# The causal convolution of a Mamba input stage: from VectorE to TensorE, with diagonals of the taps

## The chip, the cores and the metric

The kernel runs on one core of one Trainium2 chip. The metric is the device time of one execution in microseconds (us). A profile of one execution lists every instruction of the five engines with its start and duration.

## The reference

The kernel computes two transformer-like layers on an input of 4 x 1024 tokens with 256 features, each sublayer behind a layer norm and added to its input. The first sublayer is a Mamba block, and only its input stage matters here:

```
xz = layernorm(x) @ in_proj_w          # 256 -> 1024: halves x and z, 512 channels each
acc[t, d] = sum over k in 0..3 of conv_w[d, k] * xpad[t + k, d]     # three zeros ahead of each sequence
x = silu(acc + conv_b)
dt_low, B, C = split(x @ x_proj_w)     # 64, 16 and 16 columns
dt = softplus(dt_low @ dt_proj_w + dt_bias)
```

A scan over time with 16 states per channel follows, gated with silu(z) and projected back to 256 features. Behind it come a top-2 mixture of experts, an attention layer with 16 heads and a mixture in which each expert chooses its tokens.

## The kernel before

The stages run one after the other, and each ends when all its engines are done. The input stage is `norm_front` (line 109). It works on 8 chunks of 512 tokens (`CH`); a sequence is two chunks (`HB`). Channels lie on the 128 partitions, so the 512 channels are 4 tiles (`MT`), and a tile of a chunk is 128x512 in fp32, which is one PSUM bank.

The stage is a pipeline of 10 steps, written out by hand in program order for every engine; the engines meet at semaphores. In step q the chunk q is at its head (projection, convolution, silu), chunk q - 1 at its middle (`x_proj`, line 286, and `dt_proj`, line 294) and chunk q - 2 at its tail (softplus and the product dt times x).

- TensorE in step q: four x tiles of chunk q (`in_proj`, line 275, two matmuls each), `x_proj` of chunk q - 1, the transposes of the normalised rows of chunk q + 1 (`turn_rows`, line 262, in two pairs), z tiles 0 and 1, `dt_proj` of chunk q - 1, z tiles 2 and 3. `PLACES` (line 167) is the list of all uses of the shared banks in this order. Banks 0 to 2 (`NIN`) are dealt out round robin along it, and `bank_free` (line 248) makes TensorE wait until the earlier user of a bank has been read. Bank 3 (`CBANK`) belongs to the convolution, banks 4 to 7 to `dt_proj`.
- ScalarE: copies the x tiles from PSUM into `xpad` (`copy_x`, line 351), the tail's Exp between the first and the second of them, `copy_xd`, half of the transposed rows (`copy_turned`, line 347), the tail's four Ln (`logs`), silu of z tiles 0 and 1, silu of the convolved tiles 0 and 1 (`silu_conv`, line 359), Abs of the four dt tiles, then silu of z and of the convolved tiles 2 and 3. Its function tables are loaded on a change of function: Exp, Ln and Silu, once each per step.
- VectorE: `convolve` (line 486) is four instructions per tile. The first multiplies with tap 0 and adds the bias, the next two add a tap each in PSUM bank 3, the last adds its tap and writes `conv` in SBUF. Tile 0 comes first in a step, then the softplus terms of chunk q - 2 (`softplus_terms`, line 505), the other half of the transposed rows, tiles 1 to 3, and the split of B and C into bf16 parts (`split_bc`, line 523).
- GpSimd normalises rows two chunks ahead (`normalise`, line 584; chunk 0 is done by VectorE and ScalarE) and forms dt and dt times x of chunk q - 2.
- SyncE issues all loads and stores (line 185 on): x of chunks 0 and 1, the identity, `w_in`, x of chunks 2 and 3, then `loads` (x_proj, dt_proj, taps and bias), the other chunks of x, the scan's weights, and in each step the stores of results to memory, from where the scan reads them.

```
for tap in range(NTAP):          # convolve, on VectorE, cut
    if tap == 0: dve.tensor_scalar(acc, src, taps[:, m, 0:1], cbias[:, m:m + 1], ALU.mult, ALU.add)
    else: dve.scalar_tensor_tensor(out=..., in0=src, scalar=taps[:, m, tap:tap + 1], in1=acc, op0=ALU.mult, op1=ALU.add)
```

Of the kernel before, what the change touches and what calls it, by code (L numbers as in the profile page):

```python
# [14 lines left out]
P = 128  # L15
# [58 lines left out]
def front_weights(n, g):  # L74
# [5 lines left out]
    w_in_loads = Loads(n, "front_w_in", [(w_in[:, :, :], g["w_in"].rearrange("(k p) n -> p k n", p=P))])  # L80
    loads = Loads(n, "front", [(w_x[:, :, 0:NBC], g["w_x"][:, RANK:XD].rearrange("(m p) n -> p m n", p=P)),
                               (w_x[:, :, NBC:XD], g["w_x"][:, 0:RANK].rearrange("(m p) n -> p m n", p=P)),
                               (w_dt[NBC:XD, :], g["w_dt"]),
                               (w_dt[XD:XD + 1, :], g["dt_bias"].rearrange("(o d) -> o d", o=1)),
                               (taps[:, :, :], g["conv_w"].rearrange("(m p) k -> p m k", p=P)),
                               (cbias[:, :], g["conv_b"].rearrange("(m p) -> p m", p=P))])
    return w_in, w_x, w_dt, taps, cbias, w_in_loads, loads
# [21 lines left out]
def norm_front(nc, g, load_from, bc_parts, dram, weights, for_scan, early):  # L109
    with ExitStack() as ctx:  # L110
        n = Names(nc, ctx, "front")
        PS, X, ident = g["PS"], g["X"], g["ident"]
        w_in, w_x, w_dt, taps, cbias, w_in_loads, loads = weights
# [12 lines left out]
        conv = n.sb("conv", [P, MT, CH])  # L126
# [13 lines left out]
        x_copied, conv_step, silu_x = n.sem("x_copied"), n.sem("conv_step"), n.sem("silu_x")  # L140
# [14 lines left out]
        NIN, CBANK, DTBANK = 3, 3, 4  # L155
# [12 lines left out]
        for q in range(NCH + 1):  # L168
            PLACES += [("x", q, m) for m in range(MT) if head(q)]
            PLACES += [("xd", q - 1, 0)] if mid(q) else []  # L170
            PLACES += [("t", q + 1, pair) for pair in range(2) if head(q + 1)]
            PLACES += [("z", q, m) for m in range(MT) if head(q)]
# [12 lines left out]
        def _(sp):  # L185
# [7 lines left out]
            if not g["ident_loaded"]:  # L193
                g["ident_loaded"] = True
                sp.dma_start(ident[:, :], g["c_ident"]).then_inc(g["ident_in"], 16)
            w_in_loads.start(sp)
# [48 lines left out]
        def _(pe):  # L245
            pe.wait_ge(g["ident_in"], 16)

            def bank_free(kind, q, m):

                i = PLACES.index((kind, q, m))  # L250
                if i >= NIN:
# [3 lines left out]
                    elif was == "z":  # L255
                        pe.wait_ge(z_done, MT * pq + pm + 1)
                    elif was == "t":
# [27 lines left out]

            def x_proj(c):
# [18 lines left out]
            for q in STEPS:  # L305
                if head(q):
                    for m in range(MT):
                        in_proj("x", q, m)
                if mid(q):
                    if q == 1:  # L310
                        loads.wait(pe)
                        pe.wait_ge(made, 4)
                    x_proj(q - 1)
                if head(q + 1):
                    for pair in range(2):
                        turn_rows(q + 1, pair)
                if head(q):
                    for m in range(2):
                        in_proj("z", q, m)
                if mid(q):  # L320
# [6 lines left out]
            for i in range(TPB):  # L327
                mm = pe.matmul(PS[:, CBANK, i * NBC:(i + 1) * NBC], bc_parts[:, i * P:(i + 1) * P], early.turn[:, :],
# [3045 lines left out]
```

## Time and profile before

| | |
|---|---|
| time, median of 3 runs | 2522.69 us (2521.80 to 2523.89) |
| span of the profiled execution, first to last instruction | 2519.8 us |
| the profiled execution's own time | not listed beside its span; the median of the runs stands 2.9 us above the span |
| busy share of the span: TensorE matmul, weight load, VectorE, ScalarE, GpSimd | 89%, 52%, 70%, 53%, 55% |
| input stage, until the scan's first load is issued | 230.35 us |
| mean granted clock of TensorE | 0.948 of full speed |

In a row of the profile, L282 is line 282 of the kernel; PE is TensorE's matmuls, PEld its weight loads, DVE VectorE, ACT ScalarE, POOL GpSimd, SP SyncE. Matmuls overlap: the recorded duration of one reaches into the next. The clock is a share of 2.4 GHz; TensorE is granted 1.00 of it or 0.50, and a number between is a mean over a stretch.

### The profile page before, as it was taken

Reading aid. Unit: us, or ns where it says so; the run is one execution under the profiler, and the core shown is the slowest. Engines: PE = TensorE matmul, PEld = TensorE weight load, DVE = VectorE, ACT = ScalarE, POOL = GpSimd, SP = SyncE. Lnnn points to the kernel's source line nnn. Section 1 sums busy time; section 2 is a strip of 40 time slices with the busy share of each in tenths; the row PEclk is TensorE's granted clock in tenths of the full one; section 3 lists DMA queues with packets and bytes.
Section 4 is the critical chain, followed back from the end, with each engine's and each line's share of the span. In section 5 each row is a group of like instructions: output and inputs, shape, how many; then the busy total and the mean of one; then the engine's idle time right before and its main releaser. Section 6 shows DMA issues by size and latency. Waiting matters only on the chain. (4 is left out here: it accounts for less than half of the span.)

```text
span 2519.8 us, 34697 instructions
## 1 busy us (share of the span) xinstructions
PE 2231.9 (89%) x11166; PEld 1307.0 (52%) x11167; DVE 1775.4 (70%) x2696; ACT 1327.1 (53%) x2550; POOL 1379.7 (55%) x1040
## 2 busy tenths in 40 slices
PE   8894888988988989499995699999998569999998
PEld 3342444544544545399993434434444336666666
DVE  7998999999999999655556888989895751111100
ACT  5777887787787786322223536666665211111110
POOL 1545999899899896277765413333333123334332
PEclk9997999999999999699997879999999779999999
DMA  5457346025025022644447623333321603333322
GB/s 167 151 188 252 101 141 200 17 84 200 18 84 201 17 67 68 212 72 71 72 62 161 132 54 80 74 78 69 78 53 57 202 27 83 69 70 71 74 51 26
DMA packets 160819, 248.95 MB, mean 99 GB/s; under 512 B 33233, under 2 KB 105745, under 8 KB 160530
## 3 DMA queue, kind: packets, MB, share of 16 engines
q1 hardware_dynamic: 131394, 208.02, 27.0%
q0 software_dynamic: 29280, 39.11, 9.5%
q8 instruction: 77, 1.26, 0.2%
q14 instruction: 68, 0.56, 0.1%
HBM read 161.08 MB, written 90.57 MB: 100 GB/s over the span
## 5 line engine op out<-in xcount | busy, mean ns | idle before, releaser
L1266 POOL TENSOR_TENSOR scan_hC<-scan_h,scan_c_all 128x1024 f32<-128x1024 f32 x256 | 612.4, 2416 | 65.6 <-DVE scan_h L1121 64.6
L1121 DVE TENSOR_TENSOR_SCAN scan_h<-scan_dA,banks 128x1024 f32<-128x1024 f32 x224 | 504.6, 2275 | 21.9 <-ACT scan_dA L1043 13.3
L896 PE MATMUL banks<-scan_hC,all_ident 128*128 128x512 f32 x1024 | 486.5, 599 | 26.4 <-DVE scan_xc L1128 26.4
L2397 ACT ACTIVATE attn_pt<-banks 128x1024 f32<-128x1024 f32 (+3 forms) x384 | 290.9, 811 | 169.3 <-PE banks L2345 167.4
L1036 ACT ACTIVATE scan_scaled<-mamba_duT,mamba_bT 128x128 f32<-128x128 f32 x1024 | 311.9, 387 | 21.9 <-PE banks L873 21.5
L2288 POOL TENSOR_SCALAR_AFFINE_SELECT attn_pt<-attn_pt 128x256 f32<-128x256 f32 x256 | 102.6, 407 | 330.0 <-ACT attn_pt L2397 326.5
L896 PEld LDWEIGHTS banks<-scan_hC,all_ident 128*128 128x128 f32 x1024 | 185.1, 191 | 179.4 <-issue 129.2
L3133 DVE TENSOR_TENSOR ffn_y<-banks,ffn_gates 128x512 f32<-128x512 f32 x31 | 21.5, 692 | 328.5 <-PE banks L2872 321.7
L3184 POOL DMA_INDIRECT out<-ffn_y,ffn_ids x64 | 105.3, 1645 | 268.5 <-DVE ffn_y L3133 257.3
L2419 DVE TENSOR_REDUCE attn_m_lo<-banks 128x1 f32<-128x512 f32 (+3 forms) x368 | 225.2, 655 | 27.8 <-PE banks L2310 21.9
L2310 PE MATMUL banks<-attn_K,attn_Q 96*128 96x512 bf16 (+3 forms) x768 | 233.1, 341 | 6.6 <-DVE attn_mask L2409 6.0
L2856 PE MATMUL banks<-ffn_xgT,ffn_w 128*128 128x512 f32 x512 | 229.5, 600 | 0.8 <-ACT ffn_xgT L2925 0.8
L2872 PE MATMUL banks<-ffn_w,ffn_hT 128*128 128x256 f32 x1024 | 228.6, 380 | 0.0
L2872 PEld LDWEIGHTS banks<-ffn_w,ffn_hT 128*128 128x128 f32 x1024 | 191.9, 190 | 28.5 <-issue 4.3
L2345 PE MATMUL banks<-attn_Q,attn_K 99*128 99x512 bf16 (+3 forms) x768 | 183.1, 327 | 1.4 <-ACT attn_pt L2397 1.1
L2932 ACT ACTIVATE ffn_hT<-banks 128x1024 f32<-128x1024 f32 x64 | 65.5, 1023 | 211.1 <-PE banks L2856 206.2
L873 PEld LDWEIGHTS banks<-all_ident,scan_scaled 128*128 128x128 f32 x1024 | 117.9, 144 | 104.4 <-DVE scan_h L1121 74.4
L2361 PE MATMUL banks<-attn_pt,attn_v_all 128*32 128x512 f32 (+3 forms) x1536 | 163.6, 498 | 0.8 <-POOL attn_pt L2288 0.6
L873 PE MATMUL banks<-all_ident,scan_scaled 128*128 128x128 f32 x1024 | 141.0, 282 | 18.6 <-DVE scan_h L1121 17.2
L2310 PEld LDWEIGHTS banks<-attn_K,attn_Q 96*128 96x128 bf16 x768 | 73.0, 98 | 162.1 <-DVE attn_m_lo L2419 68.2
L1043 ACT ACTIVATE scan_dA<-mamba_dt,mamba_a_neg 128x1024 f32<-128x1024 f32 x112 | 127.2, 1144 | 53.9 <-DVE scan_h L1121 46.4
L2856 PEld LDWEIGHTS banks<-ffn_xgT,ffn_w 128*128 128x128 f32 x512 | 96.2, 192 | 107.8 <-issue 107.1
(350 smaller groups left out, 3830.1 us busy)
## 6 DMA issues: line engine op xcount, KB each, us to landing
scan_c_all<-scratch_bc SPq DMA_DIRECT2D x64, 512.0 KB, 5.5
ffn_w<-in_e_w SPq DMA_DIRECT2D x16, 1024.0 KB, 5.3
attn_Q<-scratch_q SPq DMA_DIRECT2D x96, 128.0 KB, 4.0
scratch_x<-front_xc SPq DMA_DIRECT2D x8, 1024.0 KB, 5.7
scratch_z<-front_zs SPq DMA_DIRECT2D x8, 1024.0 KB, 7.6
scan_xc<-scratch_x SPq DMA_DIRECT2D x16, 512.0 KB, 3.7
scan_zs<-scratch_z SPq DMA_DIRECT2D x16, 512.0 KB, 4.6
scratch_o<-attn_ot SPq DMA_DIRECT2D x16, 512.0 KB
```

The costliest lines, as they stand in the source:

```text
L873: mm = pe.transpose(PS[:, (s % 2) * HALVES + half, i * P:(i + 1) * P], scaled[:, half * TPB // HALVES + i, :], ident[:, :])
L896: mm = pe.matmul(PS[:, YB + i, :], ident[:, :], hC[:, u % NHC, i * BANK:(i + 1) * BANK], start=s == 0, stop=s == NST - 1, skip_group_check ...
L1036: op = act.activation(scaled[:, t, :], duT[:, t, :], ACT.Copy, scale=bT[:, t, i:i + 1])
L1121: dve.tensor_tensor_scan(h[:, u % NH, :], decay, drive, 0.0, ALU.mult, ALU.add).then_inc(scanned, 1)
L1266: pool.tensor_tensor(hC[:, u % NHC, :], h[:, u % NH, :], c_all[:, s, :], ALU.mult).then_inc(hC_done, 1)
L2310: mm = pe.matmul(PS[:, k % NSB, at:at + width], Q[0:KR, kv, j0 + z, tile * P:(tile + 1) * P], K[0:KR, kv, k0:k0 + width], start=True, stop ...
L2345: mm = pe.matmul(PS[:, ST + 2 * pair + z, 0:BANK - lo], K[:, kv, kb * P:(kb + 1) * P], Q[:, kv, 2 * pair + z, h * BANK + lo:(h + 1) * BANK ...
L2361: mm = pe.matmul(PS[j * VW:(j + 1) * VW, OB, lo:BANK], v_all[:, b * KB + kb, kv, :], pt[:, (NSTEP * w + x) % 4, j, 0:BANK - lo], start=kb ...
L2397: act.activation(pt[:, at % 4, 2 * pair:2 * pair + 2, 0:width], PS[:, ST + 2 * pair:ST + 2 * pair + 2, 0:width], ACT.Exp, scale=HD ** -0.5 ...
L2419: dve.tensor_reduce(dst, PS[:, k % NSB, 0:nj * width].rearrange("p (j x) -> p j x", j=nj), AX, ALU.max).then_inc(piece_read, 1)
L2856: mm = pe.matmul(PS[:, HB + (hp % 2) * 2 + i, :], w1[:, s, k, (2 * hp + i) * P:(2 * hp + i + 1) * P], xgT[:, pr, k, :], start=k == 0, stop ...
L2872: mm = pe.matmul(PS[:, XB if by_half and hf else YB + z, hf * DM:(hf + 1) * DM], hT[:, pr, c, j * P:(j + 1) * P], w2[:, s, c, :], start=c ...
```

## The change

The convolution leaves VectorE. GpSimd multiplies the identity with each channel tile's four taps, which gives 16 diagonal matrices of 128x128 (`tap_diag`). TensorE multiplies each with the shifted `xpad` and sums the four in a PSUM bank. ScalarE's silu then reads that bank and adds the bias, in place of reading `conv` from SBUF. The bank is one of the round robin, which now has four banks; the convolved tiles are places `k` in the list, two ahead of the transposes and two behind z tile 1. ScalarE does its silu of the convolved tiles ahead of those of z. The taps and the bias get a load of their own, issued ahead of `w_in`. VectorE copies its half of the transposed rows in one place in every step.

```diff
@@ -78,13 +78,13 @@
     taps = n.sb("taps", [P, MT, NTAP])
     cbias = n.sb("cbias", [P, MT])
     w_in_loads = Loads(n, "front_w_in", [(w_in[:, :, :], g["w_in"].rearrange("(k p) n -> p k n", p=P))])
+    taps_loads = Loads(n, "front_taps", [(taps[:, :, :], g["conv_w"].rearrange("(m p) k -> p m k", p=P)),
+                                         (cbias[:, :], g["conv_b"].rearrange("(m p) -> p m", p=P))])
     loads = Loads(n, "front", [(w_x[:, :, 0:NBC], g["w_x"][:, RANK:XD].rearrange("(m p) n -> p m n", p=P)),
                                (w_x[:, :, NBC:XD], g["w_x"][:, 0:RANK].rearrange("(m p) n -> p m n", p=P)),
                                (w_dt[NBC:XD, :], g["w_dt"]),
-                               (w_dt[XD:XD + 1, :], g["dt_bias"].rearrange("(o d) -> o d", o=1)),
-                               (taps[:, :, :], g["conv_w"].rearrange("(m p) k -> p m k", p=P)),
-                               (cbias[:, :], g["conv_b"].rearrange("(m p) -> p m", p=P))])
-    return w_in, w_x, w_dt, taps, cbias, w_in_loads, loads
+                               (w_dt[XD:XD + 1, :], g["dt_bias"].rearrange("(o d) -> o d", o=1))])
+    return w_in, w_x, w_dt, taps, cbias, w_in_loads, taps_loads, loads


 SCAN_POOL, SCAN_ACT = (4, 12), (1, 3, 5, 7, 9, 11, 13, 15)
...
@@ -123,7 +123,7 @@
         xnT = n.sb("xnT", [P, 2, KC, CH])
         XS = 4
         xpad = n.sb("xpad", [P, MT, NTAP - 1 + SEQ])
-        conv = n.sb("conv", [P, MT, CH])
+        tap_diag = n.sb("tap_diag", [P, MT, NTAP, P])
         xc = n.sb("xc", [P, XS, MT, CH])
         zs = n.sb("zs", [P, 2, MT, CH])
         xd = n.sb("xd", [XD + 1, 2, CH])
...
@@ -152,7 +153,7 @@
         t_psum, t_act, t_dve = n.sem("t_psum"), n.sem("t_act"), n.sem("t_dve")
         last_dt, last_du = n.sem("last_dt"), n.sem("last_du")
         block = ctx.enter_context(nc.Block())
-        NIN, CBANK, DTBANK = 3, 3, 4
+        NIN, DTBANK = 4, 4

         def head(q):
             return q < NCH
@@ -168,8 +169,11 @@
         for q in range(NCH + 1):
             PLACES += [("x", q, m) for m in range(MT) if head(q)]
             PLACES += [("xd", q - 1, 0)] if mid(q) else []
+            PLACES += [("k", q, m) for m in range(2) if head(q)]
             PLACES += [("t", q + 1, pair) for pair in range(2) if head(q + 1)]
-            PLACES += [("z", q, m) for m in range(MT) if head(q)]
+            PLACES += [("z", q, m) for m in range(2) if head(q)]
+            PLACES += [("k", q, m) for m in range(2, MT) if head(q)]
+            PLACES += [("z", q, m) for m in range(2, MT) if head(q)]

         def bank_of(kind, q, m):

@@ -193,6 +197,7 @@
             if not g["ident_loaded"]:
                 g["ident_loaded"] = True
                 sp.dma_start(ident[:, :], g["c_ident"]).then_inc(g["ident_in"], 16)
+            taps_loads.start(sp)
             w_in_loads.start(sp)
             load_x(2)
             load_x(3)
@@ -254,6 +259,8 @@
                         pe.wait_ge(x_copied, MT * pq + pm + 1)
                     elif was == "z":
                         pe.wait_ge(z_done, MT * pq + pm + 1)
+                    elif was == "k":
+                        pe.wait_ge(silu_x, MT * pq + pm + 1)
                     elif was == "t":
                         pe.wait_ge(t_dve if pm else t_act, pq + 1)
                     else:
@@ -283,6 +290,15 @@
                                    xnT[:, q % 2, k, :], start=k == 0, stop=k == KC - 1)
                 mm.then_inc(in_psum, 1)

+            def convolve(q, m):
+                h = q % HB
+                bank_free("k", q, m)
+                pe.wait_ge(x_copied, MT * q + m + 1)
+                for tap in range(NTAP):
+                    mm = pe.matmul(PS[:, bank_of("k", q, m), :], tap_diag[:, m, tap, :],
+                                   xpad[:, m, h * CH + tap:h * CH + tap + CH], start=tap == 0, stop=tap == NTAP - 1)
+                mm.then_inc(conv_psum, 1)
+
             def x_proj(c):
                 pe.wait_ge(silu_x, MT * (c + 1))
                 bank_free("xd", c, 0)
@@ -306,17 +322,24 @@
                 if head(q):
                     for m in range(MT):
                         in_proj("x", q, m)
+                if q == 0:
+                    pe.wait_ge(made, 4)
+                    pe.wait_ge(taps_made, MT * NTAP)
                 if mid(q):
                     if q == 1:
                         loads.wait(pe)
-                        pe.wait_ge(made, 4)
                     x_proj(q - 1)
+                if head(q):
+                    for m in range(2):
+                        convolve(q, m)
                 if head(q + 1):
                     for pair in range(2):
                         turn_rows(q + 1, pair)
                 if head(q):
                     for m in range(2):
                         in_proj("z", q, m)
+                    for m in range(2, MT):
+                        convolve(q, m)
                 if mid(q):
                     dt_proj(q - 1)
                 if head(q):
@@ -325,7 +348,7 @@
             pe.wait_ge(early.pick_made, 1)
             pe.wait_ge(silu_x, MT * NCH)
             for i in range(TPB):
-                mm = pe.matmul(PS[:, CBANK, i * NBC:(i + 1) * NBC], bc_parts[:, i * P:(i + 1) * P], early.turn[:, :],
+                mm = pe.matmul(PS[:, 3, i * NBC:(i + 1) * NBC], bc_parts[:, i * P:(i + 1) * P], early.turn[:, :],
                                start=True, stop=True)
             mm.then_inc(early.bT_psum, 1)
             pe.wait_ge(early.dt_in, 32)
@@ -352,16 +375,17 @@
                 act.wait_ge(in_psum, 2 * MT * q + m + 1)
                 h = q % HB
                 if q >= HB:
-                    act.wait_ge(conv_step, NTAP * (MT * (q - 1 if h == 0 else q - HB) + m + 1))
+                    act.wait_ge(conv_psum, MT * (q - 1 if h == 0 else q - HB) + m + 1)
                 act.activation(xpad[:, m, NTAP - 1 + h * CH:NTAP - 1 + (h + 1) * CH], PS[:, bank_of("x", q, m), :],
                                ACT.Copy).then_inc(x_copied, 1)

             def silu_conv(q, m):
-                act.wait_ge(conv_step, NTAP * (MT * q + m + 1))
+                act.wait_ge(conv_psum, MT * q + m + 1)
                 if m == 0 and q >= XS:
                     act.wait_ge(out_x[q % XS], 16 * (q // XS))
                     act.wait_ge(du_done, MT * (q - XS + 1))
-                act.activation(xc[:, q % XS, m, :], conv[:, m, :], ACT.Silu).then_inc(silu_x, 1)
+                act.activation(xc[:, q % XS, m, :], PS[:, bank_of("k", q, m), :], ACT.Silu,
+                               bias=cbias[:, m:m + 1]).then_inc(silu_x, 1)

             def silu_z(q, m):
                 act.wait_ge(in_psum, 2 * MT * q + MT + m + 1)
@@ -385,6 +409,7 @@
             std(1)
             copy_turned(0)
             act.wait_ge(made, 4)
+            taps_loads.wait(act)
             def exps(c):
                 act.wait_ge(dt_abs, MT * (c + 1))
                 act.activation(u[:, :, :], u[:, :, :], ACT.Exp, scale=-1.0).then_inc(exp_done, 1)
@@ -417,9 +442,9 @@
                     logs(q - 2)
                 if head(q):
                     for m in range(2):
+                        silu_conv(q, m)
+                    for m in range(2):
                         silu_z(q, m)
-                    for m in range(2):
-                        silu_conv(q, m)
                 if mid(q):
                     c = q - 1
                     if c:
@@ -430,11 +455,12 @@
                         act.activation(u[:, m, :], PS[:, DTBANK + m, :], ACT.Abs).then_inc(dt_abs, 1)
                 if head(q):
                     for m in range(2, MT):
+                        silu_conv(q, m)
+                    for m in range(2, MT):
                         silu_z(q, m)
-                        silu_conv(q, m)
             act.wait_ge(early.bT_psum, 1)
             for i, state in enumerate(SCAN_ACT):
-                op = act.activation(early.bT[:, :, i], PS[:, CBANK, 0:TPB * NBC].rearrange("p (i r) -> p i r", i=TPB)[:, :, state],
+                op = act.activation(early.bT[:, :, i], PS[:, 3, 0:TPB * NBC].rearrange("p (i r) -> p i r", i=TPB)[:, :, state],
                                     ACT.Copy)
             op.then_inc(early.bT_made, 1)
             for half in range(HALVES):
@@ -483,25 +509,6 @@
                 dve.wait_ge(t_psum, 2 * c + 2)
                 dve.tensor_copy(turned(c, 1), bank_of_turn(c, 1)).then_inc(t_dve, 1)

-            def convolve(q, m):
-                h = q % HB
-                acc = PS[:, CBANK, :]
-                for tap in range(NTAP):
-                    src = xpad[:, m, h * CH + tap:h * CH + tap + CH]
-                    if tap == 0:
-                        dve.wait_ge(x_copied, MT * q + m + 1)
-                        if q or m:
-                            dve.wait_ge(conv_step, NTAP * (MT * q + m))
-                        dve.tensor_scalar(acc, src, taps[:, m, 0:1], cbias[:, m:m + 1],
-                                          ALU.mult, ALU.add).then_inc(conv_step, 1)
-                    else:
-                        dve.wait_ge(conv_step, NTAP * (MT * q + m) + tap)
-                        if tap == NTAP - 1 and q:
-                            dve.wait_ge(silu_x, MT * (q - 1) + m + 1)
-                        dve.scalar_tensor_tensor(out=conv[:, m, :] if tap == NTAP - 1 else acc, in0=src,
-                                                 scalar=taps[:, m, tap:tap + 1], in1=acc, op0=ALU.mult,
-                                                 op1=ALU.add).then_inc(conv_step, 1)
-
             def softplus_terms(c):

                 dve.wait_ge(exp_done, c + 1)
@@ -543,19 +550,12 @@
             copy_turned(0)
             loads.wait(dve)
             for q in STEPS:
-                if head(q):
-                    convolve(q, 0)
                 if q == NCH + 1:
                     split_bc(NCH - 1)
                 if tail(q):
                     softplus_terms(q - 2)
-                    if head(q + 1):
-                        copy_turned(q + 1)
-                if head(q):
-                    for m in range(1, MT):
-                        convolve(q, m)
-                        if m == 1 and head(q + 1) and not tail(q):
-                            copy_turned(q + 1)
+                if head(q + 1):
+                    copy_turned(q + 1)
                 if q + 2 < len(GROUPS):
                     chain(q + 2)
                 if q == NCH // 2:
@@ -591,6 +591,12 @@
                     pool.tensor_scalar(xn[:, c % 2, i, :], X[:, tile, :], rstd[:, tile:tile + 1], nmr[:, tile:tile + 1],
                                        ALU.mult, ALU.add).then_inc(norm_pool, 1)

+            pool.wait_ge(g["ident_in"], 16)
+            taps_loads.wait(pool)
+            for m in range(MT):
+                for tap in range(NTAP):
+                    pool.tensor_scalar(tap_diag[:, m, tap, :], ident[:, :], taps[:, m, tap:tap + 1], None, ALU.mult
+                                       ).then_inc(taps_made, 1)
             normalise(1)
             for q in STEPS:
                 if head(q + 2):
```

## Rows read from the trace of the kernel before

**Rows 1.** Windows: busy us of PE, PEld, DVE, ACT, POOL; clock; DMA.
```profile
12.00:193.00 181.00, 170.35 (x424) 75.18 (x424) 163.51 (x265) 125.38 (x190) 73.17 (x74) 0.98 0.45 161
```

**Rows 2.** Groups by line, to 231 us: busy us, mean ns, idle before.
```profile
L282 PE MATMUL banks<-front_xnT,mamba_w_in 128*128 128x512 f32 x256 | 114.6, 601 | 1.5 <-DVE front_xnT L484 1.5
L501 DVE SCALAR_TENSOR_TENSOR banks<-front_xpad,mamba_taps,banks 128x512 f32<-128x512 f32 x64 | 48.4, 756 | 2.3
...
L495 DVE TENSOR_SCALAR banks<-front_xpad,mamba_taps,mamba_cbias 128x512 f32<-128x512 f32 x32 | 25.9, 809 | 6.2 <-ACT front_xpad L356 4.5
L501 DVE SCALAR_TENSOR_TENSOR front_conv<-front_xpad,mamba_taps,banks 128x512 f32<-128x512 f32 x32 | 23.9, 748 | 1.1
```

**Rows 3.** TensorE's timeline, steps 0 and 4: start us, us, operation, idle before.
```profile
12.02 8.67 PE L282 MATMUL banks<-front_xnT,mamba_w_in 128*128 128x512 f32 x16 [1.51 <-DVE front_xnT L484]
20.52 1.04 PE L271 MATMUL banks<-all_ident,front_xn 128*128 128x128 f32 x8
21.40 13.98 PE L282 MATMUL banks<-front_xnT,mamba_w_in 128*128 128x512 f32 x32
35.21 3.60 PE L290 MATMUL banks<-front_xc,mamba_w_x 128*96 128x512 f32 x8
...
114.22 1.04 PE L271 MATMUL banks<-all_ident,front_xn 128*128 128x128 f32 x8
```

**Rows 4.** ScalarE's timeline in step 4, from copy_turned to the first silu.
```profile
114.91 0.58 ACT L349 ACTIVATE front_xnT<-banks 128x512 f32<-128x512 f32 x1
115.51 1.28 ACT L398 ACT_TABLE_LOAD   x1
116.81 2.19 ACT L398 ACTIVATE front_lw<-front_w 128x512 f32<-128x512 f32 x4
119.01 1.28 ACT L370 ACT_TABLE_LOAD   x1
120.31 1.09 ACT L370 ACTIVATE front_zs<-banks 128x512 f32<-128x512 f32 x2
```

**Rows 5.** Groups by line, 0 to 231 us: activations without and with bias.
```profile
L370 ACT ACTIVATE front_zs<-banks 128x512 f32<-128x512 f32 x32 | 18.7, 602 | 6.7 <-PE banks L282 6.6
...
L383 ACT ACTIVATE front_xn<-all_X,front_nmr,front_rstd 128x256 f32<-128x256 f32 x2 | 1.1, 592 | 0.4 <-DVE front_nmr L479 0.4
```

**Rows 6.** TensorE's timeline behind three idle stretches, then a window's busy and clock.
```profile
71.83 6.04 PE L299 MATMUL banks<-front_xd,mamba_w_dt 97*128 97x512 f32 x8 [5.85 <-DVE front_less L520]
...
196.14 5.32 PE L290 MATMUL banks<-front_xc,mamba_w_x 128*96 128x512 f32 x8 [3.09 <-ACT front_xc L364]
203.70 3.67 PE L299 MATMUL banks<-front_xd,mamba_w_dt 97*128 97x512 f32 x8 [2.24 <-DVE front_less L520]
...
72.00:76.00 4.00, 4.00 (x5) 0.50 0.00 0
```

**Rows 7.** Issues at the start, w_in's landing, and GpSimd's row instruction (ns min/median/max).
```profile
2.40 0.43 SPq L52 DMA_DIRECT2D mamba_w_in<-in_w_in  x1
10.04 0.88 SPq L52 DMA_DIRECT2D mamba_cbias<-in_conv_b  x1
...
mamba_w_in<-in_w_in SPq DMA_DIRECT2D x1, 1024.0 KB, 6.7
...
L591 POOL TENSOR_SCALAR front_xn<-all_X,front_rstd,front_nmr x28: 549/556/979, 11.4 to 129.0; 128x256 f32<-128x256 f32 x28
```

**Rows 8.** ScalarE's timeline at the last silu, and the scan's first load.
```profile
193.11 0.64 ACT L370 ACTIVATE front_zs<-banks 128x512 f32<-128x512 f32 x1
...
196.11 1.28 ACT L390 ACT_TABLE_LOAD   x1
...
230.35 0.34 SPq L790 DMA_DIRECT2D scan_b_all<-scratch_bc  x1
```

**Rows 9.** Last stage: a window as in rows 1, and TensorE's timeline.
```profile
2050.00:2250.00 200.00, 200.00 (x817) 128.81 (x816) 29.17 (x48) 39.86 (x45) 68.48 (x52) 1.00 0.29 66
...
2063.16 13.98 PE L2856 MATMUL banks<-ffn_xgT,ffn_w 128*128 128x512 f32 x32
```

More of the change, by code:

```diff
@@ L112, in norm_front @@
         PS, X, ident = g["PS"], g["X"], g["ident"]
-        w_in, w_x, w_dt, taps, cbias, w_in_loads, loads = weights
+        w_in, w_x, w_dt, taps, cbias, w_in_loads, taps_loads, loads = weights
         rows_of, a_neg, _, _, scan_loads = for_scan
@@ L139, in norm_front @@
         in_psum = n.sem("in_psum")
-        x_copied, conv_step, silu_x = n.sem("x_copied"), n.sem("conv_step"), n.sem("silu_x")
+        x_copied, conv_psum, silu_x = n.sem("x_copied"), n.sem("conv_psum"), n.sem("silu_x")
+        taps_made = n.sem("taps_made")
         xd_psum, xd_copied, bc_dve = (n.sem(x) for x in ("xd_psum", "xd_copied", "bc_dve"))
```

## The prediction

> **What bounds the kernel now.** I read the page's busy shares first (TensorE highest, VectorE next; the table above), then the stretch of the stage that the change touches, then its groups of instructions, then TensorE's and ScalarE's instructions in order of time. The shares are a mean over several stages; the input stage runs its eight chunks between 12 and 193 us and its tail to 231. In those 181 us TensorE shows 170.35 us of work and VectorE 163.51 [rows 1]: two engines side by side, both near full. What VectorE would give up is 64 + 32 + 32 convolution instructions, 48.4 + 25.9 + 23.9 = 98.2 us [rows 2]. What TensorE has to spare is the question. One fp32 matmul of 512 columns leaves two records (L282: 256 records for 8 chunks x 8 tiles x 2 halves = 128 matmuls) [rows 2]. A record's mean of 601 ns overlaps the next one, so its price is the spacing: 32 records go from 21.40 to 35.21 us, 0.43 each [rows 3]. A step (one chunk's x and z projections, the earlier chunk's two small projections, the next chunk's transposes, 20.52 to 21.40) is 16 + 16 + 8 + 8 records and 0.88 us: 6.88 + 6.88 + 3.44 + 3.44 + 0.88 = 21.5 us. Eight of these are 172 of the 181 us, so TensorE is full by its spacing too, not only by its busy row.
>
> **The change part by part.** *Taps on TensorE.* Four taps x 4 tiles x 8 chunks = 128 matmuls of 128x512 fp32, the form of L282, so 256 records x 0.43 = 110.1 us, 13.76 per step. A step becomes 35.28 us. No row shows a moving operand that begins at an odd offset; the nearest are VectorE's taps, where offsets 1 and 2 (756 ns) cost what offset 3 costs (748) [rows 2], so I add nothing.
>
> *VectorE.* It keeps about 65 of its 163 us in the stretch. Nothing of the 98.2 comes back, since nothing in the new step waits for it last: its softplus terms follow Exp early in the step and are needed by dt_proj some 25 us later.
>
> *A new wait on TensorE.* Four banks turn in the order of PLACES: x0 to x3, xd, k0, k1, t0, t1, z0, z1, k2, k3, z2, z3. So z0 takes k0's bank and waits until ScalarE's silu has read it. On ScalarE that silu stands behind copy_turned and, from step 2 on, behind two table loads and four Ln. In the step at 114 us the copy starts 0.69 us after the transposes do; the Ln load comes 0.60 after it, the Ln 1.30 later, the Silu load 2.20 later, the first silu 1.30 later [rows 3, 4]. ScalarE is idle ahead of all this and can't go ahead, since copy_turned waits for the transposes, which now stand behind k0 and k1. The silu itself gains a bias per partition and reads PSUM: without bias it took 602 ns on 512 columns; an activation with a scale and a bias per partition took 592 on 256 [rows 5]; I take 0.71, between 0.6 and 0.9. TensorE follows ScalarE by 0.05 us (196.14 behind the silu that ended by 196.11) [rows 6, 8]. So z0 starts 0.69 + 0.60 + 1.30 + 2.20 + 1.30 + 0.71 + 0.05 = 6.85 us after t0; the transposes fill 0.88 of it, and TensorE stands for 5.97. Behind z0 in its queue are z1, k2, k3, dt_proj, z2, z3 and the next x: everything. In steps 0 and 1 there is no Ln: 0.69 + 0.60 + 1.30 + 0.71 + 0.05 - 0.88 = 2.47. Step 7 turns no rows, so z0 takes x3's bank without a wait. Other banks come free in time: k2 and k3 need the copies of t0 and t1; the next x0 and x1 need the silu of k2 and k3, which ScalarE finishes within some 2 us of dt_proj's end, while z2 and z3 still run for 3.44.
>
> *TensorE's clock behind that wait.* Behind 5.85 us of idling the granted clock was 0.50, and eight records took 6.04 us; behind 3.09 us, 5.32; behind 2.24 us, 3.67, close to eight spacings [rows 6]. So a wait of 5.97 us costs 1.7 to 2.4 more (nothing, if the clock should hold); I take 2.1. One of 2.47 costs nothing (at most 1.7).
>
> *Start.* Two small loads move ahead of w_in, and of all that SP issues behind it there. The longer one's issue took 0.88 us, so w_in goes out at most 1.8 later than 2.40 and lands 6.7 behind that, at 10.9 [rows 7]; TensorE's first projection starts at 12.02 behind the copy of the turned rows [rows 3]. The cover is 1.1 us; if the small packets take more than that from the big load, the start slips, by 2 us at most I estimate. GpSimd makes 16 diagonals of 128x128 before normalise(1). An instruction twice as wide takes 556 ns, the longest of its kind 979 [rows 7]; from half of 556 to 979 that is 4.4 to 15.7 us, and I take 556: 8.9 us, from about 10 (identity and taps landed) to 19. TensorE wants the diagonals at 20.5 and the rows of chunk 1 at 27. I take nothing; the upper end is 5 us. ScalarE's new wait for the bias ends before its first copy.
>
> *Sum.* Step 0: x to 20.52 as before, then 6.88 (k0, k1) + 0.88 + 2.47 + 3.44 + 6.88 + 3.44, to 44.5. Step 1: 35.28 + 2.47, to 82.3. Steps 2 to 6: (35.28 + 5.97 + 2.1) x 5 = 216.8, to 299.0. Step 7: 35.28 - 0.88, to 333.4. The tail: before, the last Exp load but one, at 196.11, stands behind the last conv silu, and the scan's first load is issued at 230.35; the last z silu began at 193.11 for 0.64 [rows 8]. After, that load follows the last z silu directly, at 333.4 + 0.2 + 0.64 = 334.3. What is behind it (Exp, VectorE's terms, GpSimd's products, the stores) is as before, 34.24 us, so the scan begins at 368.5 instead of 230.35: **+138.1 us**. Nothing later is touched. The profiled span is 2519.8, so 2657.9; the median of the runs stands 2.9 above that span, so 2522.69 + 138.1 = **2660.8**.
>
> **A rule weighed.** The rows give 0.43 us a record, 0.86 a matmul. The Trainium skill (TensorE: Matmul & The Clock Gate, section Back-to-back issue gap) has a sustained stream of 512-column matmuls go at about 131 ns each, and its page FP8 and Floating Point Precision (TensorE Precision Notes) says that true fp32 makes 4 passes. By these a matmul is an estimated 0.52 us, and the 320 matmuls of the stage after the change take 107 us less than by the rows: +31, or 2553. No row here shows that pace.
>
> **Rivals.** (1) *The wait stays, the clock holds.* Minus 5 x 2.1: 2650. For it: the clock fell behind only two of the three idle stretches; against: those two are the ones of 3 us or more [rows 6].
> (2) *z0 doesn't wait,* because ScalarE gets to the silu sooner: minus 5 x 8.07 and 2 x 2.47, 45.3: 2615. For it: ScalarE is busy only 125.38 of 181 us [rows 1]; against: the order of its instructions is fixed, and from 114.91 to the silu they stand back to back [rows 4].
> (3) *The start is late:* slow diagonals and w_in behind the small loads, plus 5 to 7; with a fallen clock in steps 0 and 1 as well, plus 3.4: 2666 to 2671. For it: GpSimd's longest 979 ns; against: from about 10 to 20.5 us there are 10.5 us for 8.9.
> (4) *Not slower: VectorE holds TensorE back.* 0.43 us could be a pace forced on TensorE by VectorE, which touches a PSUM bank in all 128 convolution instructions; without them every record of the stage would run faster. The stage has 384 + 256 = 640 such records, all on the path after the change, so it breaks even where a record falls to 0.43 - 138.1 / 640 = 0.21 us, half. Against: in the last stage VectorE is busy 29.17 of 200 us, and 32 records take 13.98 us, the very value of 21.40 [rows 3, 9].
> (5) *The taps are hidden* (no change): TensorE would need 13.76 us of room in a step; it has 181 / 8 - 21.5 = 1.1.
>
> **How the numbers follow.** Forecast 0.62, (1) 0.15, (2) 0.09, (3) 0.10, the skill's pace 0.01, (4) 0.02, (5) 0.01. Waits of half the length would give 2638. The range 2634 to 2675 holds the forecast, (1), (3) and a half of (2) and leaves the rest out. A change of 0.2% (5 us) is about what a measurement can tell here: faster 0.02, within it 0.01, slower 0.97.
>
> **What would show it.** The scan's first load near 368 us; a new group of 256 records on TensorE with a spacing of 0.43; the conv silu at 0.7 us; VectorE near 65 us in the stage; z0's first record of steps 2 to 6 behind some 6 us of idling that ends with the conv silu, then about 2 us lost at clock 0.50; 2.5 us of idling in steps 0 and 1; none ahead of k0 in step 0. The prediction is wrong if TensorE's records come faster, if z0 doesn't wait, or if steps 2 to 6 are not near 43.4 us.

## The result and the profile after

The changed kernel takes **2661.99 us** (median of 4 runs, 2660.5 to 2662.83), the kernel before 2522.76 (median of 4, 2521.8 to 2523.89): a ratio of **1.0555, 95% interval 1.054 to 1.057**, or 139.2 us more. The profiled execution took 2661.34 us, with a span of 2659.6 (before: 2519.8).

The page's first part, each engine's busy time, share of the span and instructions:

```profile
span 2659.6 us, 35071 instructions
PE 2353.1 (88%) x11422; PEld 1359.7 (51%) x11423; DVE 1688.1 (63%) x2568; ACT 1335.2 (50%) x2550; POOL 1394.2 (52%) x1056
```

TensorE has 256 instructions and 121 us more than before, VectorE 128 and 87 us less. The whole difference lies in the input stage. Its eight chunks, columns as in [rows 1]:

```profile
12.00:334.00 322.00, 288.10 (x673) 127.29 (x674) 84.99 (x146) 131.83 (x188) 84.52 (x85) 0.95 0.27 96
```

Where [rows 1] had 181 us with TensorE and VectorE both near full, there are now 322, in which VectorE is busy for a quarter and TensorE idle for 34 us. The stage's groups (answering [rows 2] and [rows 5]):

```profile
L289 PE MATMUL banks<-front_xnT,mamba_w_in 128*128 128x512 f32 x256 | 128.8, 661 | 35.4 <-ACT front_xc L387 33.3 <-DVE front_xnT L510 2.1
L298 PE MATMUL banks<-front_xpad,front_tap_diag 128*128 128x512 f32 x256 | 112.5, 592 | 0.0
L387 ACT ACTIVATE front_xc<-banks,mamba_cbias 128x512 f32<-128x512 f32 x32 | 20.4, 685 | 6.5 <-PE banks L298 6.4
L598 POOL TENSOR_SCALAR front_tap_diag<-all_ident,mamba_taps 128x128 f32<-128x128 f32 x16 | 9.5, 614 | 6.7 <-DMA mamba_cbias<-in_conv_b 6.7
```

The second line is the change: 256 records that were not there. The first is what it brings with it: the projections now stand idle for 33.3 us, and the wait ends with ScalarE's convolution silu. TensorE in order of time, steps 0, 2, 3 and 7 (answering [rows 3]):

```profile
12.64 10.10 PE L289 MATMUL banks<-front_xnT,mamba_w_in 128*128 128x512 f32 x16 [2.15 <-DVE front_xnT L510]
22.58 7.03 PE L298 MATMUL banks<-front_xpad,front_tap_diag 128*128 128x512 f32 x16
29.45 1.04 PE L278 MATMUL banks<-all_ident,front_xn 128*128 128x128 f32 x8
32.74 3.70 PE L289 MATMUL banks<-front_xnT,mamba_w_in 128*128 128x512 f32 x8 [2.25 <-ACT front_xc L387]
...
101.48 1.03 PE L278 MATMUL banks<-all_ident,front_xn 128*128 128x128 f32 x8
108.27 6.66 PE L289 MATMUL banks<-front_xnT,mamba_w_in 128*128 128x512 f32 x8 [5.75 <-ACT front_xc L387]
...
152.46 6.75 PE L289 MATMUL banks<-front_xnT,mamba_w_in 128*128 128x512 f32 x8 [5.75 <-ACT front_xc L387]
...
320.01 3.60 PE L289 MATMUL banks<-front_xnT,mamba_w_in 128*128 128x512 f32 x8
```

Sixteen tap records go from 22.58 to 29.45, 0.43 us each, the spacing of [rows 3]. In steps 2 to 6 the z projection waits for 5.75 us, and the same 8 records that take 3.60 in step 7 take 5.1 to 6.75 behind that. ScalarE during the wait of step 2 (answering [rows 4]):

```profile
102.12 0.60 ACT L372 ACTIVATE front_xnT<-banks 128x512 f32<-128x512 f32 x1 [6.71 <-PE banks L278]
102.73 1.28 ACT L423 ACT_TABLE_LOAD   x1
104.03 2.19 ACT L423 ACTIVATE front_lw<-front_w 128x512 f32<-128x512 f32 x4
106.23 1.28 ACT L387 ACT_TABLE_LOAD   x1
107.53 1.26 ACT L387 ACTIVATE front_xc<-banks,mamba_cbias 128x512 f32<-128x512 f32 x2
```

ScalarE idles for 6.71 us, until the transposes are there; then copy, load, four Ln, load, and only then the silu that frees z0's bank. The first z record follows at 108.27. TensorE's clock around it (a window's busy times, then the clock, as in [rows 6]):

```profile
110.00:112.00 2.00, 2.00 (x4) 0.83 (x3) 0.00 (x0) 0.00 (x0) 2.00 (x2) 0.50 0.06 23
112.00:114.00 2.00, 2.00 (x4) 0.86 (x3) 0.00 (x0) 0.60 (x1) 2.00 (x3) 0.50 1.03 385
114.00:116.00 2.00, 2.00 (x5) 0.76 (x4) 0.00 (x0) 0.60 (x1) 2.00 (x3) 0.94 0.31 117
```

After the 5.75 us without work the granted clock is 0.50, the lower of its two levels (1.2 GHz), and near 1 again from 114 on. The end of the stage (answering [rows 8]): the last Exp load but one, and the scan's first load, which before stood at 230.35.

```profile
337.99 1.28 ACT L415 ACT_TABLE_LOAD   x1
...
371.77 0.34 SPq L796 DMA_DIRECT2D scan_b_all<-scratch_bc  x1
```

So the scan starts 141.4 us later; the span is 139.8 longer.

### The profile page after: what moved, and what is told of

Same layout as the page of the kernel before. It is cut to its first block and busy times, and to the rows that moved or that the text cites. A ratio compares the mean times of both kernels' runs of the same rounds, so it can differ in the third digit from the quotient of the medians.

```text
span 2659.6 us, 35071 instructions
## 1 busy us (share of the span) xinstructions
PE 2353.1 (88%) x11422; PEld 1359.7 (51%) x11423; DVE 1688.1 (63%) x2568; ACT 1335.2 (50%) x2550; POOL 1394.2 (52%) x1056
## 5 line engine op out<-in xcount | busy, mean ns | idle before, releaser
L289 PE MATMUL banks<-front_xnT,mamba_w_in 128*128 128x512 f32 x256 | 128.8, 661 | 35.4 <-ACT front_xc L387 33.3
```

## The experiments

Three prices were to be told apart: the 256 records themselves, the wait for z0 with its clock loss, and the freed VectorE, which could have given something back. Each run stands against runs of the kernel before on its own chip (2520 to 2521 us there), so ratios are compared; 0.01 of ratio is 25.2 us. Where a trace is compared, it is by the start of the scan's first load.

### Half of the taps

Taps 2 and 3 are left out, so this kernel computes a convolution of two taps.

```
-                for tap in range(NTAP):
+                for tap in range(2):
                     mm = pe.matmul(..., start=tap == 0,
-                                   stop=tap == NTAP - 1)
+                                   stop=tap == 1)
```

> The changed kernel with two of the four taps on TensorE (taps 2 and 3 are left out of the sum). Theory: 128 records fewer at 0.43 us, all on the path, the wait at z0 as before since it is counted from the transposes: 2662 - 55 = 2607, between 2600 and 2613. Rival (a good part of the taps lies beside ScalarE's work, and the waits would only grow by what the taps lose): less than 30 us faster, 2632 or more.

Measured: 2605.59 us, ratio 1.0337 (1.032 to 1.0355), so 0.0218 or 55 us below the changed kernel. Group of the taps:

```profile
L298 PE MATMUL banks<-front_xpad,front_tap_diag 128*128 128x512 f32 x128 | 57.6, 592 | 0.0
```

128 records fewer are worth 128 x 0.43 = 55.0 us, and the trace gives that back (the scan's first load at 315.75 instead of 371.77, 56.0). The wait for z0 stays at 5.75 in steps 2 to 6, since ScalarE's order has not changed. Four taps cost 110 us by this.

### The same taps from bf16

```
-    xpad = n.sb("xpad", [P, MT, NTAP - 1 + SEQ])
+    xpad = n.sb("xpad", [P, MT, NTAP - 1 + SEQ], BF16)
-    tap_diag = n.sb("tap_diag", [P, MT, NTAP, P])
+    tap_diag = n.sb("tap_diag", [P, MT, NTAP, P], BF16)
```

> The changed kernel with xpad and the diagonals in bf16 (the convolution is then computed from rounded x and taps); all else is fp32. Theory: a tap leaves one record in place of two, and a record of 512 bf16 columns takes half of 0.43 us, so the taps cost 128 x 0.215 = 27.5 in place of 110 us; the wait at z0 stays: 2662 - 82 = 2580, between 2570 and 2595. It remains slower than before by 57. Rival (the tap is paced by its weight load and not by its columns): one record of 0.43, 2662 - 55 = 2607.

Measured: 2581.24 us, ratio 1.0242 (1.0224 to 1.0259), 79 us below the changed kernel. The group, and TensorE in step 3, the taps of k0 and k1 and the transposes behind them:

```profile
L298 PE MATMUL banks<-front_xpad,front_tap_diag 128*128 128x512 bf16 x128 | 30.3, 379 | 1.0 <-ACT front_xc L387 1.0
...
108.24 1.89 PE L298 MATMUL banks<-front_xpad,front_tap_diag 128*128 128x512 bf16 x8
109.97 1.04 PE L278 MATMUL banks<-all_ident,front_xn 128*128 128x128 f32 x8
```

One record per matmul instead of two, and 8 of them in 1.73 us, 0.216 each: a tap costs a quarter of what it costs in fp32. 128 x (0.86 - 0.216) = 82.4 us; the trace shows 80.7 (scan's first load at 291.06). The Trainium skill (TensorE: Matmul & The Clock Gate, Back-to-back issue gap) gives 216 ns for an isolated 512-column matmul and about 131 for a sustained stream. This stream runs at the first figure, and this trace does not show the second.

Together the two runs say what the step of the sum "256 records x 0.43" said: the stage pays for the records one by one, with no room beside them.

### The silu ahead of the copy

On ScalarE the Ln of the earlier chunk and the two silus of k0 and k1 go ahead of the copy of the turned rows.

```
-                if head(q + 1):
-                    copy_turned(q + 1)
                 if tail(q):
                     logs(q - 2)
                 if head(q):
                     for m in range(2):
                         silu_conv(q, m)
+                if head(q + 1):
+                    copy_turned(q + 1)
+                if head(q):
                     for m in range(2):
                         silu_z(q, m)
```

> The changed kernel with ScalarE's order turned: the four Ln and the silu of convolved tiles 0 and 1 stand ahead of copy_turned, so that k0's bank is free when TensorE gets to z0. Theory (TensorE bounds the stage; on top of its records it loses the waits at z0, 5 x 5.75 + 2 x 2.25 = 33 us in the trace of after, and 12.9 us of low clock behind them): steps 3 to 6 lose the whole wait and the clock loss, 4 x 8.2; step 2, where the softplus terms come late, keeps about half, so some 5; steps 0 and 1 lose 2.25 each. 2662 - 43 = 2619, between 2612 and 2630, and the records behind the transposes at 0.43 us. Rival (the stage is paced by ScalarE's chain of Ln, silu and Abs, which is as long in any order): the wait comes back elsewhere in the step, at k0 or at the next x0, and the time stays within 10 us of 2662.

Measured: 2615.25 us, ratio 1.0372 (1.0355 to 1.0389), 46 us below the changed kernel; the trace shows 46.9. The projections' group, z0 of step 3, and the scan's first load:

```profile
L289 PE MATMUL banks<-front_xnT,mamba_w_in 128*128 128x512 f32 x256 | 115.0, 602 | 2.8 <-DVE front_xnT L511 2.1 <-ACT front_xc L387 0.7
...
132.74 3.60 PE L289 MATMUL banks<-front_xnT,mamba_w_in 128*128 128x512 f32 x8
...
324.87 0.34 SPq L797 DMA_DIRECT2D scan_b_all<-scratch_bc  x1
```

33.3 us of waiting are 0.7 now, and z0's 8 records take 3.60 again: 32.6 of wait and some 13 of clock, 45.5, are what came back. This kernel is still 95 us slower than the kernel before: the wait was a third of the loss, and made by the order of ScalarE's instructions alone.

### The wait filled

To part wait and clock, six fp32 matmuls of 512 columns into a bank that nobody needs then are put where TensorE waits, in steps 2 to 6; they add work and no result.

```
+                if tail(q) and head(q + 1):
+                    pe.wait_ge(less_done, MT * (q - 1))
+                    for _ in range(6):
+                        pe.matmul(PS[:, DTBANK, :], ident[:, :],
+                                  xnT[:, q % 2, 0, :], start=True, stop=True)
                 if head(q):
                     for m in range(2):
                         in_proj("z", q, m)
```

> The changed kernel with 6 fp32 matmuls (12 records, 5.2 us, into a bank of dt_proj that is free then, overwritten later) put into the wait at z0 in steps 2 to 6. Nothing else is changed. Theory (the eight z records behind the wait are slow because TensorE idled and its granted clock fell): z0 and z1 take 3.6 us again, 12.9 us in all are won, 2662 - 13 = 2649, between 2645 and 2653, and the granted clock stays at 1.00 over the steps. Rival (these records are slow because their operands or bank come late): nothing is won, 2661 to 2665.

Measured: 2645.35 us, ratio 1.0492 (1.0475 to 1.051), 16 us below the changed kernel; the trace shows 11.5 for its one execution. TensorE in step 3, the stage's window and the scan's first load:

```profile
144.06 5.32 PE L341 MATMUL banks<-front_xnT,all_ident 128*128 128x512 f32 x12
149.97 3.70 PE L289 MATMUL banks<-front_xnT,mamba_w_in 128*128 128x512 f32 x8 [0.60 <-ACT front_xc L391]
...
12.00:324.00 312.00, 303.03 (x738) 134.26 (x739) 85.25 (x147) 133.85 (x192) 84.78 (x85) 1.00 0.28 99
...
360.23 0.34 SPq L800 DMA_DIRECT2D scan_b_all<-scratch_bc  x1
```

Sixty useless records make the kernel faster, since z0's 8 records take 3.70 us instead of 6.75 and the clock stays at 1.00 over the stage. That is the second term of the wait by itself: 11.5 us by the trace, 12.9 by the records of the changed kernel (below).

### The kernel before, with half of VectorE's taps

If VectorE had been the engine that set the pace of the kernel before, its freed time would be worth something, and the change would have had a gain to set against its costs. Here the kernel before leaves out two of VectorE's four taps (taps 2 and 3 by the edit; 64 instructions, 48 us).

```
-                for tap in range(NTAP):
+                for tap in range(2):
...
-    dve.scalar_tensor_tensor(out=conv[:, m, :] if tap == NTAP - 1 else acc, ...
+    dve.scalar_tensor_tensor(out=conv[:, m, :] if tap == 1 else acc, ...
```

> The kernel before with two of the four taps on VectorE (taps 1 and 2 are left out of the sum): 64 instructions of 756 ns less, 48.4 us of VectorE's time in the stage. It measures what VectorE's time is worth there. Theory (TensorE is as full as VectorE, 21.5 us of records in a step of 22.6): at most the 9 us by which the eight steps exceed TensorE's records, and the 3.1 us by which x_proj of the last chunk waits for the last convolution: 2522.7 - 5 to - 14, about 2512. Rival (VectorE alone holds the stage, and the change took 98 us off the engine that matters): about 40 us or more, 2482 or less.

Measured: 2512.07 us against 2520.97, ratio 0.9963 (0.9949 to 0.9977). The stage's window:

```profile
12.00:185.00 173.00, 167.66 (x418) 75.01 (x419) 138.40 (x206) 123.23 (x185) 75.80 (x72) 0.98 0.47 165
```

Instructions of 48 us taken off VectorE give 8.9 us (7.2 by the trace, the scan's first load at 223.16); TensorE is then busy 167.66 of 173 us. VectorE's own busy time fell by only 25 us, from 163.51, since others of its instructions grew (the first product of split_bc from 761 to 1416 ns). TensorE had been the bound nearly all along: the first 48 us of taps are worth 9, and only 5 us of room are left in the stage for the other 50.

### Tap 3 on ScalarE instead

A lighter move from the kernel before: ScalarE makes tap 3 and the bias in one activation out of the x bank, and VectorE adds three taps to it.

```
+                act.activation(conv[:, m, :], PS[:, bank_of("x", q, m), :],
+                               ACT.Identity, scale=taps[:, m, NTAP - 1:NTAP],
+                               bias=cbias[:, m:m + 1]).then_inc(tap3_done, 1)
                 act.activation(xpad[...], ...)
...
-                for tap in range(NTAP):
+                for tap in range(NTAP - 1):
+                    # tap 0 adds conv, the others acc
```

> The kernel before with one tap moved to ScalarE in place of all to TensorE: an activation from the x tile's bank multiplies with tap 3 and adds the bias, VectorE adds the three other taps. VectorE loses 32 x 0.81 = 26 us, ScalarE gains 32 x 0.75 = 24 on 125 of 181. Theory (TensorE has 21.5 us of records in a step of 22.6): a few us won at most, 2515 to 2523, as ScalarE's copies of x come 0.75 us later each. Rival (VectorE alone holds the stage): some 20 us won, 2503 or less. Slower by more than 5 us would say that ScalarE's order sets the pace.

Measured: 2522.41 us against 2520.97, ratio 1.0006 (0.9997 to 1.0015): no change in the total, where a gain was thought possible. The group and the window:

```profile
L362 ACT ACTIVATE front_conv<-banks,mamba_cbias,mamba_taps 128x512 f32<-128x512 f32 x32 | 24.9, 777 | 9.8 <-PE banks L284 9.8
...
12.00:193.00 181.00, 166.82 (x412) 73.52 (x413) 151.90 (x231) 141.09 (x212) 78.58 (x69) 0.97 0.45 157
```

VectorE gives up 12 us and not the 26 expected: among others its first tap, which now reads a second tile from SBUF, takes 1.0 us instead of 0.81. ScalarE has 24.9 us of new activations, each ahead of a copy that TensorE waits for. By the trace the stage even ends later, with the scan's first load at 234.68 instead of 230.35. No gain fits a TensorE with 1 us of room in a step; what took back the rest is not shown.

### Why the start is later

The first tap record is at 22.58, where the transposes of the kernel before stood at 20.52 [rows 3]: 2 us late, of which the prediction had none. Two causes were thought of: the loads of taps and bias, now ahead of w_in, and GpSimd's diagonals. The first alone, in the kernel before (the two loads start ahead of w_in's; VectorE waits for them as well):

```
+            taps_loads.start(sp)
             w_in_loads.start(sp)
...
             loads.wait(dve)
+            taps_loads.wait(dve)
```

> The kernel before with nothing but the loads of taps and bias moved ahead of w_in. Theory (the 2 us by which the changed kernel's first x tiles ended later, 22.58 against 20.52, come from these two loads, in the way of x of chunk 1): TensorE's first projection starts near 12.6 in place of 12.02 and its first transposes of chunk 1 near 22.5. Rival (GpSimd's diagonals or ScalarE's added wait make it): 12.0 and 20.5 as before. The time moves by 2 us at most, which only the trace can tell.

Measured: 2524.35 us in one run beside a median of 2520.97, and a start like that of the kernel before:

```profile
11.93 8.58 PE L283 MATMUL banks<-front_xnT,mamba_w_in 128*128 128x512 f32 x16 [1.52 <-DVE front_xnT L485]
```

So the early loads are not the cause. The other, in the changed kernel: GpSimd holds its diagonals back until VectorE is through the small instructions of the first layer norms.

```
             taps_loads.wait(pool)
+            pool.wait_ge(small, 2 * CHAIN)
             for m in range(MT):
```

> The changed kernel with GpSimd's 16 diagonals begun only when the row statistics of chunk 1 are done (one more wait on GpSimd ahead of them). The earlier loads alone left TensorE's start at 11.93, so the 2 us of the changed kernel's late start have another cause. Theory (GpSimd's diagonals, from 7.21 to 16.7 us, slow VectorE's small instructions of chunk 1 from 0.16 to 0.3 us beside them, the copy of the turned rows ends 0.6 later, and TensorE's first tiles then run longer at the low clock): VectorE's chain takes 0.16 each again, the first projection starts near 12.0 and its 16 records take 8.6; the diagonals end near 21.3, so k0 starts near 21.5 in place of 22.58. Rival (the small instructions were slow for another reason, such as the transfers that land then): 0.3 us and 12.6 again.

Measured: 2662.15 us in one run, and 1.1 us less to the scan's first load (370.65). First VectorE and TensorE here, then VectorE and GpSimd in the changed kernel:

```profile
10.20 0.15 DVE L497 TENSOR_TENSOR front_diff<-front_diff 128x4 f32<-128x4 f32 x1
...
12.03 9.03 PE L289 MATMUL banks<-front_xnT,mamba_w_in 128*128 128x512 f32 x16 [1.51 <-DVE front_xnT L510]
20.90 7.11 PE L298 MATMUL banks<-front_xpad,front_tap_diag 128*128 128x512 f32 x16
```

```profile
9.76 0.31 DVE L492 TENSOR_TENSOR front_mean<-front_stats 128x4 f32<-128x4 f32 x1
...
10.34 0.34 DVE L497 TENSOR_TENSOR front_diff<-front_diff 128x4 f32<-128x4 f32 x1
10.60 0.32 DVE L498 TENSOR_SCALAR front_var<-front_var 128x4 f32<-128x4 f32 x1
...
7.21 9.48 POOL L598 TENSOR_SCALAR front_tap_diag<-all_ident,mamba_taps 128x128 f32<-128x128 f32 x16 [6.69 <-DMA mamba_cbias<-in_conv_b]
```

With GpSimd out of the way an instruction of 128x4 takes 0.15 us again instead of 0.34, and TensorE starts at 12.03 as before instead of 12.64: 0.6 of the 2.06 us come from the diagonals. The other 1.4 lie in the first 16 records, which take 10.10 us in the changed kernel, 9.03 here and 8.67 in the kernel before. Their cause stays open: in the other five runs with the early diagonals they took 9.07 to 9.91 us, so that the first tap came between 21.60 and 22.58, and the granted clock is 1.00 from 12 to 20 us in all of them, so it isn't the low clock that the expectation names. In the total 1 us can't be told apart.

### Both repairs at once

The bf16 taps and the silu ahead of the copy, the two that gave most.

> The changed kernel with both edits: bf16 xpad and diagonals (the convolution is computed from rounded x and taps), and Ln and silu ahead of copy_turned. If the two savings simply added, 2581 - 45 = 2536. Theory says less: with bf16 taps a step's k0 and k1 are over by 12.0 us and the transposes by 12.9, while ScalarE, which starts its Ln load behind copy_xd at 11.1, reaches k0's silu only at 15.9 and frees the bank at 16.6; so z0 waits 3.7 us again in steps 2 to 6, and up to 1.7 each is lost to the clock: 2554 to 2563. Rival (waits at z0 are gone with the order): 2536. Either way it stays slower than before, since a step has 25.0 us of TensorE records against 21.5.

Measured: 2561.51 us, ratio 1.016 (1.0143 to 1.0177). Beside bf16 alone the new order gave 0.0082, 21 us, less than half of its 46. TensorE and ScalarE in step 3:

```profile
104.96 1.04 PE L278 MATMUL banks<-all_ident,front_xn 128*128 128x128 f32 x8
109.58 5.40 PE L289 MATMUL banks<-front_xnT,mamba_w_in 128*128 128x512 f32 x8 [3.58 <-ACT front_xc L387]
...
103.43 0.59 ACT L402 ACTIVATE front_xd<-banks 96x512 f32<-96x512 f32 x1 [2.84 <-PE banks L306]
104.04 1.28 ACT L423 ACT_TABLE_LOAD   x1
...
108.84 1.27 ACT L387 ACTIVATE front_xc<-banks,mamba_cbias 128x512 f32<-128x512 f32 x2
```

From x_proj's copy at 103.43 to the end of the first silu ScalarE needs 6.1 us. Fp32 taps of k0 and k1 with the transposes cover 6.88 + 0.88 of it; bf16 taps only 1.73 + 0.88. Making the taps cheap takes away the cover under which the reordered silu hid. No version with taps on TensorE comes below the kernel before.

## Why the prediction was right, and where it was not

The forecast of 2660.8 us stands beside 2662.0, but its steps did not all hold; some misses cancel, and the last 2 us of the agreement are luck. By its own steps:

- **The taps: held.** 256 records, spacing (29.45 - 22.58) / 16 = 0.43 us, 110 us; half of them gave back 55. An odd offset of the moving operand cost nothing: all 256 records last 590 to 593 ns.
- **The wait for z0: held in cause and place.** 5.75 us in each of steps 2 to 6 and 2.25 in steps 0 and 1 (predicted 5.97 and 2.47), none in step 7: 33.25 us instead of 34.8. The chain on ScalarE is the one predicted, link by link; the silu took 0.685 instead of 0.71, and reordering took the wait away.
- **The clock: right in kind, low in size.** The eight records behind the five waits took 6.66 + 6.75 + 5.10 + 5.96 + 6.40 = 30.87 us, five times 3.60 is 18.0: 12.9 lost where 10.5 was said. It varies from 1.5 to 3.15 us between waits of the same length, so [rows 6], with one or two cases, could not fix it better. The short waits of 2.25 us, priced at nothing, cost 0.1 here, but one of them, in step 0 of the bf16 taps, cost 1.8 (eight records in 5.40 us, with the clock at 0.50).
- **The start: the step that missed.** "I take nothing" was wrong by 2.06 us, and the argued cover of the loads was not at issue: the loads did no harm. GpSimd made the diagonals from 7.21 to 16.69, 9.48 us for the 8.9 predicted, earlier than "from about 10", and in doing so slowed VectorE's first small instructions, a collision that the prediction did not look for: 0.6 us. The other 1.4 stand in the first 16 records, cause open. Rival (3) has the sign, not the cause.
- **VectorE near 65 us in the stage: missed.** It was 85. The convolution went as predicted, but split_bc's instructions took some 13 us more than before (its second cast 1.34 us in the mean instead of 0.50, its last product 1.53 instead of 0.72), since they ran beside GpSimd (below); the rest is mostly that the two stretches don't hold quite the same instructions. Since nothing in these steps waits for it, it cost nothing.
- **The tail.** 33.78 us from the Exp load to the scan's first load (predicted 34.24).

Scan start: predicted 368.5, measured 371.77, 3.3 later: start +2.1, clock +2.4, waits -1.6, tail -0.5, and 0.9 spread over the steps that the rows don't resolve. Behind it, the span grew 1.6 us less than the scan start; no run here says why, and it is of the size by which runs of one kernel differ. That brings the total within 1.2 us of the forecast.

**The rivals.** (1) The clock held only where the wait was filled, and 11.5 to 16 us came back (predicted 10.5). (2) z0 without a wait was 46 us below the changed kernel (predicted 45.3), but only with another order on ScalarE. (4) VectorE's PSUM traffic does not set TensorE's pace: VectorE's share of the stage fell from 163.51 of 181 to 85 of 322 us and the spacing stayed at 0.43. (5) fell with the half taps: each tap is paid for.

## What to carry to other kernels

Before work is moved to the less busy of two engines, price that engine by the spacing of its instructions through one whole step: a step here had 21.5 of its 22.6 us taken, and 110 us of new work cost 110. Then follow each bank or buffer that the new order passes on: who frees it, what stands ahead of the freeing instruction on its engine, and whether that waits for something the new order has put later; on TensorE add the clock behind every such wait of some 6 us. And do not add up two repairs that each hide behind what the other shortens.

## What was not expected of the hardware

VectorE's instructions grew while GpSimd worked, out of proportion to their size: 128x4 from 0.15 to 0.34 us beside the diagonals (above), and two of split_bc's beside GpSimd's products. Of the changed kernel, VectorE in step 3, then GpSimd:

```profile
148.50 0.41 DVE L538 CAST front_bc_mid<-front_bc_rest 32x512 bf16<-32x512 f32 x1
148.95 1.53 DVE L539 CAST mamba_bc_parts<-front_bc_rest 32x512 bf16<-32x512 f32 x1
150.51 1.63 DVE L541 TENSOR_TENSOR mamba_bc_parts<-front_bc_rest,front_bc_mid 32x512 bf16<-32x512 f32 x1
...
148.93 5.56 POOL L612 TENSOR_TENSOR front_lw<-front_lw,front_less 128x512 f32<-128x512 f32 x4 [30.94 <-ACT front_lw L423]
```

Two casts of the same size: the one that ended before GpSimd began took 0.41 us, the one that began 0.02 after it 1.53, as long as one GpSimd instruction (5.56 / 4 = 1.39) and a little. The kernel before has the same instructions with GpSimd idle beside them (its next one, at 163.96, follows 13.69 us without work):

```profile
153.25 0.41 DVE L531 CAST front_bc_mid<-front_bc_rest 32x512 bf16<-32x512 f32 x1
153.70 0.42 DVE L532 CAST mamba_bc_parts<-front_bc_rest 32x512 bf16<-32x512 f32 x1
154.15 0.68 DVE L534 TENSOR_TENSOR mamba_bc_parts<-front_bc_rest,front_bc_mid 32x512 bf16<-32x512 f32 x1
```

For its last chunk, beside GpSimd's product from 204.11 on, they take 1.37, 1.38 and 1.64 us there too. The Trainium skill (SBUF — State Buffer, Who interferes with whom) has a cast in one of VectorE's 2-port modes wait for the whole of a GpSimd instruction that was first, and an instruction with two SBUF inputs contend with one that reads SBUF. These rows agree.

Nor was it expected that idle matmuls pay: 60 records without a use, 11.5 us less to the scan.
